# Second LayerNorm: the scaling of each block moved from GpSimd to VectorE, and the steps around it placed at earlier units

## The diff under test

VectorE now does the four subtract-and-multiply instructions of a block, directly behind its reciprocal, in place of GpSimd; TensorE's `turn_norm` waits on VectorE's counter for them. GpSimd keeps only the splits: all of W1, block 0, block 1, all of W2, block 2, block 3. Root and reciprocal stand one unit earlier (14 for 15), the turn three units earlier (15 for 18), modulation four (16 for 20), router and sigmoid four (18 for 22, 19 for 23), the mask two (22 for 24).

```diff
--- before.py
+++ after.py
@@ -160,15 +160,15 @@
 NALL = NU + NB * NQ
 TURN_LEAD = 2
 COPY_AT, BACK_AT = 9, 11
-MEAN_AT, ROOT_AT, SCALE_AT, SPREAD_AT = 13, 15, 15, 18
-MODULATE_AT, ROUTE_AT, GATE_AT, MASK_AT = 20, 22, 23, 24
+MEAN_AT, ROOT_AT, SCALE_AT, SPREAD_AT = 13, 14, 14, 15
+MODULATE_AT, ROUTE_AT, GATE_AT, MASK_AT = 16, 18, 19, 22
 DOWN_LAG = 4
 COMBINE_LAG = 8
 OUT_LAG = 10
 BIAS_AT = NQ // 2
 
 FW = 4
-XS = 2 + 2 * TPB
+XS = 2 + 3 * TPB
 BY_VECTOR = [q % 4 == 3 for q in range(NB * NQ)]
 VECTOR_DONE = [BY_VECTOR[:q + 1].count(True) for q in range(NB * NQ)]
 SCALAR_DONE = [BY_VECTOR[:q + 1].count(False) for q in range(NB * NQ)]
@@ -402,7 +402,6 @@
         s_back = sem("projected_block_turned")
         s_x2 = sem("second_norm_step")
         s_sq = sem("block_deviation")
-        s_xs = sem("block_scaled")
         s_xT = sem("normalised_block_turned")
         s_h2 = sem("modulated_block")
         s_h2h = sem("modulated_block_high")
@@ -745,9 +744,20 @@
                     dve.bn_aggr(mv[:, t, :], stats[:, t, :]).then_inc(s_x2, 1)
 
             def scale_block(b):
+                done = 1 + XS * b + 1 + 2 * TPB
                 dve.wait_ge(s_sq, b + 1)
                 dve.reciprocal(rstd[:, TPB * b:TPB * (b + 1)],
                                rstd[:, TPB * b:TPB * (b + 1)]).then_inc(s_x2, 1)
+                dve.wait_ge(s_x2, done + 1)
+                if b >= 2:
+                    dve.wait_ge(s_xT, b - 1)
+                elif b == 0:
+
+                    dve.wait_ge(s_atT, 2 * CH)
+                for t in range(TPB):
+                    k = TPB * b + t
+                    dve.tensor_scalar(xn2[b % 2][:, t * P:(t + 1) * P], xt[:, k, :], mv[:, k, 0:1],
+                                      rstd[:, k:k + 1], ALU.subtract, ALU.mult).then_inc(s_x2, 1)
 
             def mask(b):
                 dve.wait_ge(s_ez, b + 1)
@@ -1055,27 +1065,15 @@
 
             pool.wait_ge(s_sc, ALL["sc"])
 
-            def split_weights(n, parts):
+            def split_weights(n):
                 loaded, full, high, low = ((s_ld_w1, w1_f, k1h, k1l), (s_ld_w2, w2_f, k2h, k2l))[n]
                 pool.wait_ge(loaded, 16)
-                for k in parts:
+                for k in range(FW):
                     c = slice(k * E * HID // FW, (k + 1) * E * HID // FW)
                     pool.tensor_copy(high[:, c], full[:, c]).then_inc(s_fwh, 1)
                     pool.wait_ge(s_fwh, FW * n + k + 1)
                     pool.tensor_tensor(low[:, c], full[:, c], high[:, c], ALU.subtract).then_inc(s_fw, 1)
 
-            def scale(b):
-                pool.wait_ge(s_x2, 1 + XS * (b + 1))
-                if b >= 2:
-                    pool.wait_ge(s_xT, b - 1)
-                elif b == 0:
-
-                    pool.wait_ge(s_atT, 2 * CH)
-                for t in range(TPB):
-                    k = TPB * b + t
-                    pool.tensor_scalar(xn2[b % 2][:, t * P:(t + 1) * P], xt[:, k, :], mv[:, k, 0:1],
-                                       rstd[:, k:k + 1], ALU.subtract, ALU.mult).then_inc(s_xs, 1)
-
             def split_block(b):
                 c = slice(b * TB, (b + 1) * TB)
                 pool.wait_ge(s_h2, b + 1)
@@ -1086,17 +1084,11 @@
                 pool.wait_ge(s_h2h, b + 1)
                 pool.tensor_tensor(hTl[:, c], h2[b % 2], hTh[:, c], ALU.subtract).then_inc(s_h2l, 1)
 
-            split_weights(0, range(FW))
-            scale(0)
+            split_weights(0)
             split_block(0)
-            scale(1)
-            split_weights(1, range(0, 1))
             split_block(1)
-            split_weights(1, range(1, FW - 1))
-            scale(2)
-            split_weights(1, range(FW - 1, FW))
+            split_weights(1)
             split_block(2)
-            scale(3)
             split_block(3)
 
 
@@ -1355,7 +1347,7 @@
                 mm.then_inc(s_back, 1)
 
             def turn_norm(b):
-                pe.wait_ge(s_xs, TPB * (b + 1))
+                pe.wait_ge(s_x2, 1 + XS * (b + 1))
                 if b:
                     pe.wait_ge(s_ez, b)
                 for t in range(TPB):
```

## What the kernel has to compute

```python
x = x + ga * attn(h, w_qkv, b_qkv, w_out, b_out)
h = _layernorm(x, axis=-1) * (1 + cb) + sb          # (x - mean) / sqrt(var + eps)
probs = sigmoid(h @ Wg + bg)
weights = probs * (probs > 0.5)
hid = relu(einsum('td,edh->eth', h, W1) + b1[:, None, :])
expert_out = einsum('eth,ehd->etd', hid, W2) + b2[:, None, :]
x = x + gb * einsum('te,etd->td', weights, expert_out)
```

## The kernel as it stood

| | before |
|---|---|
| median of 3 runs | 1069.89 us (1069.66 to 1070.27) |
| profiled execution, time / span | 1070.27 us / 1068.5 us |
| busy, TensorE / VectorE / ScalarE / GpSimd | 94% / 85% / 74% / 70% |
| mean granted TensorE clock | 0.976 |
| TensorE busy, 800 to 840 us, per 10 us | 8.85, 7.50, 9.50, 9.94 us |
| TensorE busy, 840 to 880 us, per 10 us | 9.70, 9.00, 6.00, 7.70 us |
| TensorE busy, 880 to 920 us, per 20 us | 17.93, 20.00 us |

### One profiled run, no edit

One profiled execution on the slowest core, in us unless ns is written; L12 is line 12 of the kernel. 1 busy time (PEld: TensorE's weight loads), 2 busy tenths in 40 slices (PEclk: granted clock), 3 DMA queues, 4 the chain that ended last, 5 costly groups with the idle time before them and its releaser, 6 DMA issues.

```text
span 1068.5 us, 26712 instructions
## 1 busy us (share of the span) xinstructions
PE 1009.5 (94%) x10372; PEld 796.3 (75%) x10372; DVE 906.1 (85%) x1538; ACT 791.6 (74%) x992; POOL 751.5 (70%) x632
## 2 busy tenths in 40 slices
PE   4688999999999999999999999999998979999997
PEld 2455777887778777787877778778787756878775
DVE  7876799999999999999999999997854647888887
ACT  4474877778777777878777777788786657878875
POOL 3366889989899898989989899898899572000000
PEclk9896999999999999999999999999999989999998
DMA  8387353626436263353725436264532317034000
GB/s 208 136 280 161 63 131 54 146 51 116 107 60 153 40 138 88 78 126 66 138 51 115 118 52 150 47 127 102 160 123 94 142 21 139 21 69 69 21 11 10
DMA packets 141072, 106.37 MB, mean 100 GB/s; under 512 B 112361, under 2 KB 116978, under 8 KB 140178
## 3 DMA queue, kind: packets, MB, share of 16 engines
q1 hardware_dynamic: 140946, 104.67, 42.4%
HBM read 36.28 MB, written 17.89 MB: 51 GB/s over the span
## 4 chain that ended last, share of the span: by engine, by line
PE 48%; POOL 28%; issue 15%; DVE 5%; ACT 2%; SPq 1%; POOLq 0%; DMA 0%; ACTq 0%; DVEq 0%
POOL prob_lo L460 22%; PE psB L1148 7%; PE psA L1172 5%; PE psA L1175 5%; POOL qk L992 3%; PE psB L1202 3%; PE psB L1204 3%; PE psB L1206 3%; PE psA L1382 3%; PE psA L1384 3%; PE psA L1383 3%; PE psB L1398 3%; PE psB L1400 3%; PE psB L1399 3%; SPq L1495 1%
## 5 line engine op out<-in xcount | busy, mean ns | idle before, releaser
L460 POOL TENSOR_TENSOR prob_lo<-prob,prob_hi 128x512 f16<-128x512 f32 x480 | 561.4, 1195 | 56.3 <-ACT prob L857 53.8
L856 ACT ACTIVATE prob_hi<-psA 128x1024 f16<-128x1024 f32 (+1 forms) x288 | 281.7, 978 | 152.4 <-PE psA L1175 82.0
L593 DVE TENSOR_REDUCE mxp<-psB 128x1 f32<-128x512 f32 (+3 forms) x640 | 347.7, 600 | 22.8 <-PE psB L1153 11.3
L857 ACT ACTIVATE prob<-psA 128x1024 f32<-128x1024 f32 (+1 forms) x288 | 280.5, 974 | 0.0
L1202 PEld LDWEIGHTS psB<-v,prob_hi 128*128 128x128 f16 x2176 | 201.0, 96 | 57.5 <-issue 28.0
L1202 PE MATMUL psB<-v,prob_hi 128*128 128x65 f16 x2176 | 236.2, 194 | 8.0 <-POOL prob_lo L460 7.8
L1172 PE MATMUL psA<-Qx,Kx 69*128 69x512 f32 (+3 forms) x640 | 240.9, 381 | 2.8 <-ACT prob L857 2.8
L1204 PE MATMUL psB<-v,prob_hi 128*128 128x64 f16 x2176 | 235.1, 196 | 0.0
L1206 PE MATMUL psB<-v,prob_lo 128*128 128x65 f16 x2176 | 233.4, 192 | 0.0
L1175 PE MATMUL psA<-Ql,Kl 128*128 128x512 f32 (+3 forms) x640 | 230.1, 370 | 0.0
L1148 PE MATMUL psB<-Kx,Qx 68*128 68x512 f32 (+3 forms) x640 | 207.5, 414 | 4.8 <-DVE mxp L593 3.3
(11 more groups left out here) (186 smaller groups left out, 1448.7 us busy)
## 6 DMA issues: line engine op xcount, KB each, us to landing
Kl<-qk_parts SPq DMA_DIRECT2D x128, 128.0 KB, 3.0
Ql<-qk_parts SPq DMA_DIRECT2D x64, 192.0 KB, 3.3
Kx<-qk_parts SPq DMA_DIRECT2D x64, 128.0 KB
v<-v_scratch SPq DMA_DIRECT2D x32, 256.0 KB, 5.8
att_scratch<-att SPq DMA_DIRECT2D x14, 512.0 KB, 4.3
Qx<-qk_parts SPq DMA_DIRECT2D x32, 192.0 KB
v_scratch<-prob_hi SPq DMA_DIRECT2D x16, 256.0 KB, 2.5
v_scratch<-prob_lo SPq DMA_DIRECT2D x16, 256.0 KB, 2.8
```

The source lines that it names most:

```text
L460: engine.tensor_tensor(strip(prob_lo, h, j), prob[:, j % (2 * NP), c0:c1], strip(prob_hi, h, j), ALU.subtract).then_inc(s_pl[LOW_BY[j]], 1)
L593: red = dve.tensor_reduce(mxp[:, qt, k0 // TB:k0 // TB + 1], ring(k)[:, col:col + w], AX.X, ALU.max)
L856: act.activation(prob_hi[:, 2 * n:2 * n + 2, :].rearrange("p a b -> p (a b)")[:, c0:c1], scores, ACT.Exp)
L857: act.activation(prob[:, 2 * (p % NP):2 * (p % NP) + 2, :].rearrange("p a b -> p (a b)")[:, c0:c1], scores, ACT.Exp).then_inc(s_exp, 1)
```

## Measured

Run time went up by 0.78%.

The change made the kernel slower: 1078.41 us (median of 4, 1077.55 to 1079.39) against 1070.08 us (median of 4), a ratio of 1.0078 with a 95% interval of 1.0060 to 1.0096. The forecast was 1065.0 us. The profiled execution has a span of 1075.0 us against 1068.5 us.

The account below looks back on a forecast made before the run. TensorE was taken to bound the unit list; 5.5 us from the earlier spread plus 1.0 for router and turns less 2 for the clock gave 4.5 to 5 us gained: 1065.0 us, range 1061.5 to 1068.0.

Parts of the forecast that it names:

- standing nearer would gain 1.0 us: At the first unit needing combine 0: router and turns, formerly behind TensorE's stall, now stand ahead, worth 1.0 us.
- TensorE's waits for GpSimd's scaling would go: Before the turns of blocks 2 and 3: waits of 5.58 and 1.82 us and the slow stretch go, up to 9.9 us.
- the scaling costs VectorE four times 0.2 us: On VectorE: four short instructions, about 0.2 us each, 0.87 us for four, replace 5.21 us on GpSimd in block 2.
- the spread of the router's weights caps the gain: At the first combine: the spread gains 5.5 us only; TensorE arrives some 4 us early and stalls, lowered clock costing about 2 us.
- the small delays in the attention units would be hidden: In the attention units: VectorE's scaling delays three low parts by about 0.6 us, hidden by the stall at combine 0.
- The way to slower that was named: VectorE's order and two table loads hold up low parts, W2 starts 6 us late: about 1072 us; slower given 0.03.

## Afterwards

### Why the prediction was wrong

**The cause of the slowdown.** The change made the kernel 0.78% slower because its nearer unit numbers made TensorE wait for VectorE twice. At block 2 VectorE's scaling (the four subtract-and-multiply instructions) met GpSimd's split of the expert weights W2 and took 6.38 us in place of 1.12 us; since it now stands ahead of the last attention unit's low part in VectorE's order, TensorE waited 6.73 us. At block 3 the turn stands one unit behind its scaling, and TensorE came to it 4.29 us early. The granted clock fell to 0.50 with each wait. With GpSimd made to wait during that scaling the loss fell from 0.78% to 0.15%; with block 3 alone turned, modulated, routed and masked at the old unit numbers it fell to 0.29%; with both it was 0.09%, with an interval of -0.02% to 0.19%. The new unit numbers alone, with the scaling still on GpSimd, lost 0.76%, and the new scaling alone, with the old unit numbers, 0.28%. So the nearer placement alone is enough for nearly all of the loss, and the held scaling costs this much only where the placement exposes it. The two halves do not add up (0.76% and 0.28% against 0.78%), as each brings TensorE to waits of its own.

**That standing nearer would gain 1.0 us.** This is the step that failed by most. The forecast gave the earlier turns and router a gain of 1.0 us, since they now stand ahead of the wait for the first combine, and put the cost of standing nearer behind the scaling at nothing. The nearer unit numbers by themselves, with the scaling left on GpSimd, made the kernel 7.5 us slower (1078.3 against 1070.8 us).

**That TensorE's waits for GpSimd's scaling would go.** Right by the letter: 7.4 us of them went. The forecast took the removal of the named waiter for the removal of the wait. The turn of block 3 waited on a chain (add to x, statistics, root, reciprocal, scaling). The scaling in it fell from 3.13 to 1.11 us, but with the turn three units earlier the wait grew from 1.82 to 4.29 us; and with the new scaling at the old unit numbers it was still 1.66 us.

**That the scaling costs VectorE four times 0.2 us.** This step failed too, at block 2, and the forecast had no term for it. It took its price, 0.87 us for four, from statistics instructions that ran while GpSimd idled. Alone, four scalings take 1.11 us, some 0.28 us each; beside the split of W2 they took 6.38 us, and 5.20 us with the old unit numbers. The trace of the kernel before had two signs of it. VectorE's 8x512 mask instruction took 0.67 us three times and 1.64 us once, and the long one ran beside a GpSimd cast. And GpSimd's four scalings, 3.13 to 3.15 us in blocks 0, 1 and 3, took 5.21 us in block 2, where VectorE was at work: the first two of them took 2.35 and 1.31 us, the other two 0.79 us each. So some 2.1 us of the 5.21 us that the forecast took for the price of the scaling on GpSimd was the two engines holding each other.

```profile
852.46 1.64 DVE L754 SCALAR_TENSOR_TENSOR prob<-prob 8x512 f32<-8x512 f32 x1
...
852.52 1.05 POOL L1063 CAST Kl<-qk_parts 128x1024 fp32r<-128x1024 f32 x1
...
886.19 3.13 POOL L1076 TENSOR_SCALAR v<-xt,mv,rstd 128x128 f32<-128x128 f32 x4 [4.64 <-DVE rstd L749]
...
889.65 0.67 DVE L754 SCALAR_TENSOR_TENSOR att<-att 8x512 f32<-8x512 f32 x1
```

The Trainium skill, in "SBUF — State Buffer", section "Who interferes with whom", states that VectorE and GpSimd share one pair of SBUF ports as an exclusive lock, that `tensor_scalar` is among the instructions that can take the pair when its operands meet certain conditions, and that whoever is second waits for the whole instruction of the first. The runs agree: beside a GpSimd that split weights without a pause the scalings ended with GpSimd's instructions, and once GpSimd was made to wait they took 1.12 us again. That it is the ports, and not something else that the two engines share, no run here isolates.

**That the spread of the router's weights caps the gain.** The forecast let the transfer of the router's weights start 5.5 us earlier and TensorE stall for it. Right as a mechanism, but not what set the time of the change: the transfer was issued 3.8 us earlier, and TensorE came so late that the first combine did not wait for the transfer at all. It did cap the kernel with the new scaling at the old unit numbers, where TensorE waited 7.32 us for that combine; with half of W2 split earlier that wait fell to 1.41 us and the kernel took 1063.8 us against 1070.5 us. There lies a gain of the size that the forecast promised, and it needed the old unit numbers and another order on GpSimd.

**That the small delays in the attention units would be hidden.** The forecast had VectorE's scaling delay three low parts by 0.6 us each, hidden by the stall for the transfer. TensorE's waits for low parts other than the long one were 4.7 us in all (11.4 less 6.7) against 2.5 us before. The first combine did not wait for its transfer, so there was no stall to hide them. But the growth is not the scaling's: with the scaling on VectorE at the old unit numbers they were 2.4 us, and with the scaling left on GpSimd at the nearer ones 4.7 us.

**The way to slower that was named.** The forecast's one way to a slower kernel had VectorE's order and two extra table loads of ScalarE hold up the low parts, so that W2 starts late. VectorE's order holding a low part is half of what came. The two table loads came as well, with the nearer unit numbers (ScalarE has 994 instructions for 992, and a load takes 1.28 us); no run here separates their cost. The harm was put into a late W2; in fact W2 was done 3.8 us earlier than before (871.9 for 875.7 us) and TensorE lost its time directly.

### What to carry to other kernels

Before work is moved to another engine, read what that engine's instructions take while the old engine is busy with its other work, not what they take when it idles; instructions of one line and shape with very different durations in the profile are the sign. When a consumer is placed nearer behind its producer in a static order, check the distance against the whole chain for every block: here one unit was enough for blocks 0 and 1 and 4.29 us short for block 3. And where an order has several waits in a row, take them out one by one: removing the first two here only brought TensorE to the third.

### What the runs showed of the hardware

VectorE's four instructions and GpSimd's took turns, one for one: in the change the four ended at 866.14, 868.55, 869.53 and 871.95 us, each within 0.1 us behind the end of a GpSimd instruction (866.05, 868.47, 869.45, 871.87 us). While GpSimd issued its split back to back, four scalings that take 1.12 us alone took 6.38 us, 5.20 us and, where the split of W2 ended soonest, 4.47 us; GpSimd's own instructions in the first of these cases took 2.34 and 1.04 us, no more than when VectorE left them alone. In another case GpSimd was the one that waited: released by the end of VectorE's scaling, its first cast took 1.42 us for the usual 1.04 us. In the kernel before, GpSimd's first scaling of block 2 took 2.35 us for the usual 0.79 us, beside low parts and the mask on VectorE.

The granted clock fell to 0.50 (the level of 1.2 GHz) with waits of 5.58, 6.73, 7.24 and 7.32 us and with those of 4.29 and 4.46 us; behind 1.82 us in the kernel before it did not fall. Short waits went either way. Around two waits of 0.99 and 1.46 us it fell in one run (0.57 on the mean of 868 to 872 us) and stayed at 1.00 in another. Around waits of 1.00, 1.63 and 1.45 us it fell in the run with the nearer unit numbers alone (0.60 on the mean of 872 to 876 us). Behind waits of 0.56 and 1.02 us at block 1 it fell in two runs and stayed at 1.00 in two others.
